# Input projection from tile 5 on as three products of split operands, with unstaged weight loads in the head

### What does this kernel compute?

```python
xr, gate = split(x @ W_in.T, 2, axis=-1)                 # the input projection and the gate
xr = xr + t_emb[:, None, :]
xc = silu(depthwise_conv(xr, W_conv, 4 taps, causal) + b_conv)
xn = (xc - mean(xc)) / sqrt(var(xc) + 1e-5) * ln_g + ln_b
Bm, Cm, dt = split(xn @ W_xproj.T, 3, axis=-1)
dt = tanh(dt @ W_dt.T + b_dt) * 0.01
Ad = 1.0 - dt * tanh(A_log)
Bd = Bm * minimum(norm(xn, axis=-1), 1.0)
# over time, for every sequence, h is 16 x 1024
h = clip(h * Ad_t + Bd_t * xn_t, -10, 10);  y_t = C_t @ h
y = ys + D * xn
return x + (y * silu(gate)) @ W_out.T
```

### Which lines change?

The 16 quarters of chunks 4 to 7 (tiles 5 to 12) are computed as three float32r products, high*high, high*low and low*high, instead of one float32 product. ScalarE and GpSimd split the weights win into high and low parts in tiles 1 to 4 (through the buffers yt_hi and yt_lo), these go to a tensor in device memory, and from tile 5 on they are read back quarter by quarter into a ring of two slots that lies in win's place. The chunks 4 to 7 of x are split on the two engines too. In the head the first chunk and the first quarter of weights are loaded whole, the weights of gate and output are loaded straight to where their low parts will stand, and the order of several steps changes.

```diff
+SPLIT = 4
+FIRST_SPLIT_TILE = TPC * SPLIT - 3
...
-        win = sb("win", [P, KI // 2, KD, CH])
+        win, ring = in_place_of("ring", "win", [P, KI // 2, KD, CH])
...
-        wg_lo = sb("wg_lo", [P, KD, DI], F32R)
+        wg_raw, wg_lo = in_place_of("wg_lo", "wg_raw", [P, KD, DI])
...
-        wo_lo = sb("wo_lo", [P, KI, DM], F32R)
+        wo_raw, wo_lo = in_place_of("wo_lo", "wo_raw", [P, KI, DM])
...
+            def store_parts(q):
+                for part, (source, ready) in enumerate(((yt_hi, win_high), (yt_lo, win_low))):
+                    sp.wait_ge(ready, q + 1)
+                    sp.dma_start(win_parts[:, q, part].bitcast(F32), source[:].bitcast(F32).rearrange("p k x -> p (k x)")).then_inc(parts_stored, 16)
+
+            def load_ring(T, slot):
+
+                f, q = chunk_part(T)
+                q += slot
+                if T == FIRST_SPLIT_TILE:
+                    sp.wait_ge(*filled("xr", SPLIT - 1, 2 * slot + 1))
+                    sp.wait_ge(win_low, 2 * slot + 2)
+                    sp.wait_ge(parts_stored, 32 * (slot + 1))
+                else:
+                    sp.wait_ge(*filled("xr", *last_part(T, slot)))
+                for part in range(2):
+                    sp.dma_start(ring[:, 2 * slot + part].bitcast(F32).rearrange("p k x -> p (k x)"), win_parts[:, q, part].bitcast(F32))\
+                        .then_inc(ring_loaded[slot], 16)
...
             sp.dma_start(early_consts[:], first_consts).then_inc(first_loaded, 16)
+            load_chunk(0)
+            load_in(0)
             for dst, src in ((wx3, w_x3), (wdt[:], w_dt)):
                 sp.dma_start(dst, src).then_inc(small_loaded, 16)
-            sp.dma_start(xt[0][:, 0:2, :], xT[0][:, 0:2, :]).then_inc(first_half, 16)
-            sp.dma_start(win[:, 0, 0:2, :], w_in[:, 0, 0:2, :]).then_inc(first_half, 16)
-            sp.dma_start(xt[0][:, 2:KD, :], xT[0][:, 2:KD, :]).then_inc(xt_loaded[0], 16)
-            sp.dma_start(win[:, 0, 2:KD, :], w_in[:, 0, 2:KD, :]).then_inc(win_loaded[0], 16)
...
+                if T == FIRST_SPLIT_TILE:
+                    load_ring(T, 1)
+                if FIRST_SPLIT_TILE <= U < QUIET:
+                    load_ring(U, 0)
...
                 if U < TILES:
                     stack_first(U)
-                if T == 0:
-                    load_chunk(2)
+                if 1 <= T <= KI // 2:
+                    store_parts(T - 1)
+                if FIRST_SPLIT_TILE < U < QUIET:
+                    load_ring(U, 1)
...
+                if f >= SPLIT:
+                    high, low = (ring[:, 2 * (q % 2) + i, :, part * P:(part + 1) * P] for i in range(2))
+                    for kd in range(KD):
+                        for w, x in ((high, chunk_hi), (high, chunk_lo), (low, chunk_hi)):
+                            mm = nc.tensor.matmul(wb[bank][:, part * CH:(part + 1) * CH], w[:, kd, :], x[:, kd, :],
+                                                  start=(kd == 0 and w is high and x is chunk_hi), stop=(kd == KD - 1 and w is low))
+                for kd in range(KD if f < SPLIT else 0):
                     mm = nc.tensor.matmul(wb[bank][:, part * CH:(part + 1) * CH], win[:, q, kd, part * P:(part + 1) * P],
                                           xt[f % 2][:, kd, :], start=(kd == 0), stop=(kd == KD - 1))
...
+            def high_win(q):
+                act.wait_ge(*filled("ou", q))
+                wait_above_zero(act, parts_stored, 32 * q)
+                nc.scalar.activation(yt_hi[:].rearrange("p k x -> p (k x)"), win[:, q].rearrange("p k x -> p (k x)"), ACT.Copy).then_inc(win_high, 1)
+
+            def high_chunk(f):
+                act.wait_ge(xt_loaded[0], 16 * (f - SPLIT + 3))
+                nc.scalar.activation(chunk_hi[:], xt[0][:], ACT.Copy).then_inc(chunk_high, 1)
...
+            def low_win(q):
+                pool.wait_ge(win_high, q + 1)
+                nc.gpsimd.tensor_tensor(yt_lo[:].rearrange("p k x -> p (k x)"), win[:, q].rearrange("p k x -> p (k x)"),
+                                        yt_hi[:].bitcast(F32).rearrange("p k x -> p (k x)"), ALU.subtract).then_inc(win_low, 1)
+
+            def low_chunk(f):
+                pool.wait_ge(chunk_high, f - SPLIT + 1)
+                nc.gpsimd.tensor_tensor(chunk_lo[:], xt[0][:], chunk_hi[:].bitcast(F32), ALU.subtract).then_inc(chunk_low, 1)
...
             def low_yg(h, V):
-                if (h, V) == (0, 0):
-                    dve.wait_ge(stacked[NU - 1], stacked_by(1, NU - 1))
+                if 1 <= V <= KI // 2 and h == 0:
+                    dve.wait_ge(parts_stored, 32 * V)
...
             for m in range(PAIRS):
-                if m in (1, 2):
-                    dve.wait_ge(wg_parts, 2 * m)
                 update(0, 2 * m)
                 update(0, 2 * m + 1)
```

More of the change, by code:

```diff
@@ L43, in bank_orders @@
 def bank_orders():
-    orders = [[("tr0", 0), ("xp", 0), ("tr0", 1), ("xp", 1)],
-              [("tr1", 0), ("tr1", 1), ("wt", 0)]]
-    for T in range(TILES + 1):
+    orders = [[("tr0", 0), ("xp", 0), ("tr0", 1), ("xp", 1), ("xr", 1, 2), ("sm", 1), ("wt", 1)],
+              [("tr1", 0), ("tr1", 1), ("wt", 0), ("xr", 1, 1), ("xr", 1, 3), ("ga0", 0), ("ga1", 0)]]
+    for T in range(1, TILES + 1):
         U, V = T + 1, T - 1
         f, q = chunk_part(T)
-        if 1 < U < TILES:
+        if U < TILES:
             orders[0] += [("tr0", U), ("xp", U)]
             orders[1] += [("tr1", U)]
-        if T == 0:
-            orders[1] += [("xr", f, q)]
-            orders[0] += [("xr", f, q + 1)]
-        elif f < CHUNKS:
+        if f < CHUNKS:
             orders[1] += [("xr", f, q), ("xr", f, q + 1)]
@@ L101, in pieces, with in_place_of @@
             return views
+        def in_place_of(name, raw_name, shape):
+            with nc.sbuf_tensor(raw_name, shape, F32) as raw:
+                pass
+            return raw, sb(name, shape, F32R)
         def psum(name, shape):
@@ L128, in build @@
         wdt = sb("wdt", [DS, DS])
-        xt = [sb(f"xt{b}", [P, KD, CH]) for b in range(2)]
+        xt, chunk_parts = [], []
+        for b, part in enumerate(("low", "high")):
+            raw, split = in_place_of(f"chunk_{part}", f"xt{b}", [P, KD, CH])
+            xt.append(raw)
+            chunk_parts.append(split)
+        chunk_lo, chunk_hi = chunk_parts
         xg_hi = sb("xg_hi", [P, KD, P], F32R)
@@ L179, in build @@
         yt_lo = sb("yt_lo", [P, KI, P], F32R)
-        x_lo = yt_lo[:].rearrange("p k x -> p (k x)")
+        x_lo = [part[:].rearrange("p k x -> p (k x)") for part in (yt_lo, yt_hi)]
         res = sb("res", [P, DM])
@@ L197, in block_ps @@
                 return px[0][:, CH:HALF]
+            if (f, q, part) == (1, 0, 1):
+                return px[1][:, 0:CH]
+            if (f, q) == (1, 1):
+                return wb[1][:, part * CH:(part + 1) * CH]
             return quarters[f][q][:, part * CH:(part + 1) * CH]
@@ L206, in build @@
         wsum_done = sem("wsum_done")
-        first_half = sem("first_half")
+        folded = sem("folded")
+        first_high = [sem(f"first_high{i}") for i in range(2)]
         first_scaled = sem("first_scaled")
@@ L216, in build @@
         affine_loaded = sem("affine_loaded")
-        wo_loaded = [sem(f"wo_loaded{i}") for i in range(len(stage_o))]
+        wo_loaded = [sem(f"wo_loaded{i}") for i in range(KI // 2)]
         cleared = sem("cleared")
@@ L281, in build @@
         res_loaded = sem("res_loaded")
+        win_high = sem("win_high")
+        win_low = sem("win_low")
+        parts_stored = sem("parts_stored")
+        ring_loaded = [sem(f"ring_loaded{slot}") for slot in range(2)]
+        chunk_high = sem("chunk_high")
+        chunk_low = sem("chunk_low")
         stored = sem("stored")
@@ L437, in _ @@
                 first_parts(s)
[L438 to L443, removed]
+            high_parts(0, 1)
+            low_parts(0, 1)
+            high_parts(0, 2)
+            high_parts(0, 3)
+            load_out(0)
+            low_parts(0, 2)
+            low_parts(0, 3)
+            load_out(1)
+            load_chunk(2)
+            load_out(2)
+            load_out(3)
             for T in range(TILES):
@@ L478, in input_blocks @@
                     mm.then_inc(bank_ready[bank], 1)
[L480 to L491, removed]
             def input_first(f, q, part):
@@ L495, in input_first @@
                     pe.wait_ge(quarter_read, 1)
+                if (f, q, part) == (1, 0, 1):
+                    pe.wait_ge(quarter_read, 3)
                 if part == 0:
@@ L503, in input_first @@
                                           xt[f][:, kd, :], start=(kd == 0), stop=(kd == KD - 1))
-                if part == 1:
+                if part == 1 or f == 1:
                     mm.then_inc(quarter_ready, 1)
@@ L583, in spread @@
                     pe.wait_ge(first_stacked, 16 * 4)
+                    pe.wait_ge(quarter_read, 6)
                 elif s == 0 or (T, m) == (0, 1):
```

(85 more changed lines are left out.)

147 lines of the change are left out of this document (75 added, 72 removed).

### What did one profiled run look like?

One profiled execution on the slowest core, in us unless ns is written; L12 is line 12 of the kernel. 1 busy time (PEld: TensorE's weight loads), 2 busy tenths in 40 slices (PEclk: granted clock), 3 DMA queues, 4 the chain that ended last, 5 costly groups with the idle time before them and its releaser, 6 DMA issues.

```text
span 615.0 us, 10725 instructions; the slowest of 8 cores (610.6 to 615.0 us)
## 1 busy us (share of the span) xinstructions
PE 583.4 (95%) x3520; PEld 358.0 (58%) x3520; DVE 478.6 (78%) x739; ACT 345.5 (56%) x845; POOL 406.1 (66%) x377
## 2 busy tenths in 40 slices
PE   6986799999999999999999999999999999999996
PEld 5872456565665656566565756665565655454543
DVE  2778696878879686886878787886968688989873
ACT  0464849383764839375683848567494847252301
POOL 2827587959586775958677795858679596646200
PEclk9988999999999999999999999999999999999999
DMA  7912321131212311131211312122211313122201
GB/s 207 317 53 81 117 96 47 61 117 61 95 39 78 104 55 71 63 124 51 77 64 65 101 62 86 52 75 99 79 50 63 101 59 98 49 85 74 86 2 51
DMA packets 32551, 50.99 MB, mean 83 GB/s; under 512 B 9440, under 2 KB 11104, under 8 KB 32496
## 3 DMA queue, kind: packets, MB, share of 16 engines
q1 hardware_dynamic: 32496, 50.31, 24.4%
HBM read 20.91 MB, written 4.19 MB: 41 GB/s over the span
## 4 chain that ended last, share of the span: by engine, by line
PE 71%; DVE 8%; issue 7%; ACT 7%; POOL 5%; DMA 1%; SPq 0%; DVEq 0%; ACTq 0%; POOLq 0%
PE py L605 16%; PE wb L475 13%; PE wb L645 13%; PE wb L546 9%; PE px L590 8%; DVE st L1388 5%; POOL dx L1158 3%; ACT cf L948 3%; PE py L619 2%; PE wb L519 2%; ACT xn L864 2%; PE wb L575 1%; PE wb L527 1%; PE px L502 1%; DMA win<-in_w_in 1%
## 5 line engine op out<-in xcount | busy, mean ns | idle before, releaser
L1388 DVE CUSTOM_DVE_ANT_0 st<-px,st,lim 128x1024 f32<-128x1024 f32 x254 | 329.4, 1338 | 69.8 <-PE px L590 69.1
L605 PE MATMUL py<-st,lhc 128*32 128x512 f32 x1024 | 124.8, 605 | 3.3 <-issue 2.7
L475 PE MATMUL wb<-xt,win 128*128 128x256 f32 x416 | 101.0, 391 | 0.0
L1084 POOL TENSOR_TENSOR tap<-tap,later 128x512 f32<-128x512 f32 x78 | 94.1, 1207 | 4.1
L590 PE MATMUL px<-stack,cf 32*128 32x512 f32 x512 | 77.7, 495 | 9.3 <-DVE st L1388 8.4
L475 PEld LDWEIGHTS wb<-xt,win 128*128 128x128 f32 x416 | 76.5, 192 | 16.7 <-issue 7.8
L590 PEld LDWEIGHTS px<-stack,cf 32*128 32x128 f32 x512 | 31.5, 181 | 58.2 <-issue 36.0
L948 ACT ACTIVATE cf<-wb 64x512 fp32r<-64x512 f32 x64 | 37.9, 593 | 47.0 <-PE wb L575 45.9
L826 ACT ACTIVATE later<-wb,early_consts 128x256 f32<-128x256 f32 x156 | 64.2, 507 | 0.0
L605 PEld LDWEIGHTS py<-st,lhc 128*32 128x32 f32 x1024 | 27.2, 110 | 58.4 <-issue 57.4
L546 PE MATMUL wb<-wg_hi,xg_hi 128*128 128x512 f32 x128 | 56.3, 440 | 2.4 <-ACT xn L905 1.5
(11 more groups left out here) (173 smaller groups left out, 1005.2 us busy)
## 6 DMA issues: line engine op xcount, KB each, us to landing
stack<-xhi SPq DMA_DIRECT2D x256, 64.0 KB, 1.9
stack<-xn SPq DMA_DIRECT2D x224, 32.0 KB, 1.8
res<-in_xtok SPq DMA_DIRECT2D x16, 256.0 KB, 2.8
out<-res SPq DMA_DIRECT2D x16, 256.0 KB, 2.3
xt<-in_xT SPq DMA_DIRECT2D x7, 512.0 KB, 4.6
sg<-in_xgate SPq DMA_DIRECT2D x13, 256.0 KB, 3.0
st<-in_w_gate SPq DMA_DIRECT2D x4, 512.0 KB, 14.2
win<-in_w_in SPq DMA_DIRECT2D x3, 512.0 KB, 9.8
```

Source lines behind the costliest of these rows:

```text
L475: mm = nc.tensor.matmul(wb[bank][:, part * CH:(part + 1) * CH], win[:, q, kd, part * P:(part + 1) * P], xt[f % 2][:, kd, :], start=(kd == ...
L605: mm = nc.tensor.matmul(py[sg_ * QROWS:(sg_ + 1) * QROWS, h * HALF:(h + 1) * HALF], lhc[T % 2][:, sg_, u, :], state(u, s, g)[:, h * HALF:( ...
L1084: nc.gpsimd.tensor_tensor(acc, acc, later[q % 2][tap - 1][:, :, :, 0:n].rearrange("p k n x -> p (k n) x"), ALU.add)\
L1388: nc.vector._custom_dve(ADD_SAT, out=state(u, s, g), in0=px[g][:], in1=before, s0=lim[T % 2][:, 0, col:col + 1], s1=lim[T % 2][:, 1, col:c ...
```

### How long did it take before?

| | before |
|---|---|
| time, median of 3 | 616.1 us |
| time of the profiled execution | 616.81 us |
| span of the profiled core (core 0) | 615.0 us |
| spans of the 8 cores | 610.6 to 615.0 us |
| TensorE busy (share of the span) | 583.4 us (95%) |
| VectorE busy | 478.6 us (78%) |
| GpSimd busy | 406.1 us (66%) |
| ScalarE busy | 345.5 us (56%) |
| granted TensorE clock, mean | 0.989 |
| DMA | 50.99 MB, mean 83 GB/s |

### Did it help?

The kernel now needs 0.96% more time.

The changed kernel took 622.5 us, the median of 9 runs (619.7 to 624.7), against 616.6 us before; the ratio is 1.0096, with a 95% interval of 1.0077 to 1.0115. Forecast was 603.5 us, in a range of 597 to 611. The time of the profiled execution was 620.47 us, the span of its slowest core, core 4, 618.6 us.

The account below looks back on a forecast made before the run. TensorE was taken to bound the kernel where the change acts. From 616.1 us, 9.5 us for the split products and 3 us for the head were taken off, giving 603.6, rounded to 603.5 us, range 597 to 611.

Parts of the forecast that it names:

- A quarter falls from 3.65 us to between 2.8 and 3.1 us: Input projection on TensorE: 24 products of 0.115 to 0.13 us a quarter; sixteen quarters save 9 to 14 us, middle 11.
- Of this, 85% reaches the end: Split tiles: 9.5 us of TensorE's saving counts, as VectorE is mostly ready when TensorE comes 1.4 us a tile earlier.
- A mean wait of VectorE of 0.27 us per update: VectorE's wait for spread products, 69.1 us over 254 updates, taken to show it mostly ready for an earlier TensorE.
- The splits on ScalarE and GpSimd find room: Splitting adds work to ScalarE and GpSimd, busy 65.78 and 73.58 of 100 us, which were said to have room.
- The ring's traffic lands in time: DMA queues: 16 MB more reads, some 2 MB a tile, at a share of 0.21; stack copies behind have time to land.
- The danger named: DMA list: ring loads stand ahead of the stack copies and could hold them up; part of the slower case, 620 us.
- The head gains 3 us: Head: TensorE, busy 7.63 and 6.75 of 10 us, waits for others; unstaged weights take waits away, 3 us gained.
- the 1 to 2 us set for it: Head: loading the whole first chunk was to start TensorE later by 1 to 2 us.
- The opposite case, 620 us: Weight loads don't hide, a product takes 0.16 us, and ring loads hold up stack copies: 620 us; slower given 0.08.

### Why was the prediction wrong?

The forecast was 603.5 us, 13 us faster than before; measured were 622.5 us, 5.9 us slower.

The main cause: what the split products give, the head and the way into the ring take back on the slowest core, and more. Shown by what was left out. With the new head alone the kernel was 4.4 us slower than before on the same chip (636.0 for 631.6 us). With the head and the split products, but no splitting of weights, half the stores, the ring's first load early and no reloads, it was about as fast as before (629.8 for 631.7 us by the medians, 614.4 for 614.6 us on the slowest of the cores that had nearly the full clock). With only the splitting of weights left out it was 4.4 us slower (636.0 for 631.7 us). So 4 to 6 us hang on the ring's stores, reloads and place in the list together; how much on each is not shown. Most of that falls between tiles 3 and 6: 106.3 us before, up to 111.0 us after, up to 113.1 us in the changed kernel on a second chip, and 105.7 us at most with the way into the ring freed.

Point by point:

- *A quarter falls from 3.65 us to between 2.8 and 3.1 us.* Right: 3.00 us, at 0.117 us a product; the weight loads hide behind 256 columns. The Trainium skill, "FP8 and Floating Point Precision", section "TensorE Precision Notes", has it that true float32 takes four passes through the array. The rows agree: 2 x 0.228 = 0.456 us in float32 against 0.117 us, a ratio of 3.9.
- *Of this, 85% reaches the end.* Wrong. Of 1.3 us a tile, the seven stretches from tile 6 to tile 13 gave 4.3 us or 0.6 us each, and 0.8 each when the ring was loaded once and never again (241.8 us for 247.5): about half, not 85%. The first quarter of a tile stands in a round that has a length of its own: contract into py, VectorE's sum, GpSimd's product, transposes, and both halves read out of py before the next contract. TensorE comes earlier and waits 0.2 to 0.45 us for GpSimd there, 2.4 to 3.1 us over the eight tiles. When the transposes were put later to fill that wait, the next contract waited 1.02 us, until VectorE had read py for the last time, and tiles 6 to 13 took 246.4 us. The numbers fit a second quarter that counts in full and a first one that counts little; no run tells the two apart. A mean wait of VectorE of 0.27 us per update said nothing of this round.
- *The splits on ScalarE and GpSimd find room.* Nearly. From tile 2 to tile 3 the splitting cost up to 1.5 us (35.3 to 36.8 us by core, for 35.3), and with the splitting of the weights left out that was gone; the whole time then lay some 1.5 us lower by ratio.
- *The ring's traffic lands in time.* Wrong, and the largest miss in the body. The danger named was to the stack copies, and TensorE waited for none of them; it was the ring itself and the gate's tile. The place of the ring's second slot was free at 231.9 us, and its load was issued at 241.6, behind other entries of SyncE's list, with 2 MB in one go; TensorE waited up to 3.71 us for it and ran on at half the clock for 2.9 us. Loading it earlier took that wait away and left a wait of 4.73 us of ScalarE for the gate's tile, which held TensorE for 2.96 us; the ratio to the kernel before was 1.007, for 1.009 to 1.010, with intervals that overlap. Leaving out the reloads alone changed nothing (1.0097), as the slowest core had lost its time earlier. Each part alone was worth little; together they were worth 4 to 6 us.
- *The head gains 3 us.* Wrong in sign, by 7 us. The busy shares of TensorE between 30 and 60 us were read as waits that unstaged loads would take away. In fact the chain there runs through small ordered steps. The 16 matmuls of the fold, free in the first wait before, now cost 1.95 us on it; with them put back the first output transposes came 2.0 to 2.5 us earlier. The whole first chunk cost less than the 1 to 2 us set for it: ScalarE's first step starts at 15.0 us for 14.3, means of eight cores. In means of the eight cores the loss is 0.7 us at that step, 2.6 us at tile 1's first transposes, with the fold in between, and 4.1 us at the first output transposes. Of what is not the fold, no run shows each part alone; the traces show three candidates: the one below, the 2.51 us that the first gate waits for its bank, and TensorE's clock between 40 and 60 us, 0.66 to 0.72 by core for 0.74 to 0.84 before.
- *The opposite case, 620 us.* Its time was near and its reasons were not: it asked for weight loads that don't hide and for late stack copies, and neither came. That the measured time lies near it is chance.

The first of these candidates, two steps of VectorE on xn, core 0 before and core 4 after, with GpSimd beside it after:

```profile
59.78 1.28 DVE L1495 SCALAR_TENSOR_TENSOR xn<-xn,nmean,grow 128x1024 f32<-128x1024 f32 x1
61.09 1.28 DVE L1498 SCALAR_TENSOR_TENSOR xn<-xn,rstd,brow 128x1024 f32<-128x1024 f32 x1
```

```profile
52.25 2.05 DVE L1585 SCALAR_TENSOR_TENSOR xn<-xn,nmean,grow 128x1024 f32<-128x1024 f32 x1
54.33 3.26 DVE L1588 SCALAR_TENSOR_TENSOR xn<-xn,rstd,brow 128x1024 f32<-128x1024 f32 x1
```

```profile
50.85 5.66 POOL L1247 TENSOR_TENSOR wg_lo<-wg_raw,wg_hi 128x1024 fp32r<-128x1024 f32 x2 [2.40 <-ACT wg_hi L1027]
```

The same two steps take 5.3 us instead of 2.6 when they run against GpSimd's subtractions, on all eight cores alike, and VectorE's next update stands right behind them, at 57.51 us. The Trainium skill, "SBUF — State Buffer", section "Who interferes with whom", says that a VectorE instruction with two inputs in SBUF and a GpSimd instruction that reads SBUF can't run at once, so that one waits for the other; the rows agree with it: 2.7 us more on VectorE, and 5.66 us for two subtractions of 2.36 us in free places.

### What carries over to other kernels?

Price a faster operation by the rounds that it stands in, not by the busy share of its engine: find, for each place, the buffer that must be read out before the next write, and count only what shortens that round. When a change moves data through a shared list of DMA issues, follow the first use of each new buffer to its place in the list and add up what is issued before it; a one-time entry can cost as much as all tiles after it give, and the slowest of eight cores pays the worst case. Small work that fills a wait at the start is free only there: look which wait it fills before moving it.

### What did the runs show of the hardware beyond this?

- After the wait of 3.71 us in tile 5 the products followed each other at 0.215 us (250.87 to 251.30, two products) instead of 0.117, until 253.2 us: the granted clock had gone to its lower level, 1.2 GHz, as the row below shows, and the stretch from 240 to 280 us has a mean of 0.96. This wait cost about 1.2 us more than its own length.

```profile
250.30:253.20 2.90, 2.89 (x14) 2.90 (x15) 2.32 (x1) 0.00 (x0) 2.90 (x2) 0.51 0.60 224
```

- Cores differ in the clock of the first 170 us, in one and the same execution. Stretches of core 0 of the kernel with the head alone, and one of core 6 beside it:

```profile
80.00:120.00 40.00, 37.62 (x204) 22.76 (x201) 27.30 (x40) 27.83 (x71) 29.92 (x24) 0.79 0.17 58
120.00:160.00 40.00, 40.00 (x218) 24.63 (x217) 26.41 (x42) 21.40 (x56) 26.55 (x24) 0.81 0.21 73
160.00:200.00 40.00, 39.80 (x232) 24.87 (x230) 28.83 (x42) 23.93 (x61) 25.75 (x24) 0.91 0.17 60
200.00:240.00 40.00, 39.60 (x244) 24.38 (x245) 31.81 (x59) 22.54 (x57) 31.75 (x27) 1.00 0.24 80
```

```profile
120.00:160.00 40.00, 39.72 (x245) 24.56 (x249) 31.62 (x48) 23.84 (x60) 30.28 (x27) 1.00 0.24 82
```

Core 0, with TensorE busy all the time, had 0.8 of the clock from 80 to 160 us and the full clock from 200 us on; core 6, as busy, had the full clock, and its span was 616.9 us for 632.8. In most executions on that chip most cores were like core 0, and the kernel before took 631.6 us there, 15 us more than on the first chip.
